# Quaternion attention's norms: one f32 product, or two rounded products of the squares' high and low parts

## The edit

For batches 1 to 3 the squares' sum is split on DVE into a rounded copy `SQH` (fp32r) and the rest `SQL` (fp32r), and PE takes two fp32r matmuls with a rounded copy `SQMR` of the 0/1 matrix in place of one f32 matmul. Batch 0 keeps the f32 product. `SQH` lies where `N2` lies, `SQL` where the squares lie. `SQMR` is one 128x128 copy, made with the other constants.

```diff
@@ -2342,7 +2342,7 @@
             self.WR[nm] = c.place(f"WR{nm}", [128, 2, 256], F32R, at=c.top)
         self.WH = {nm: pt(f"WH{nm}", [128, 2, 256], F32R) for nm in "qkv"}
         self.BVO = pt("BVO", [128, 2, 256])
-        self.SQM = pt("SQM", [128, 128])
+        self.SQM, self.SQMR = pt("SQM", [128, 128]), pt("SQMR", [128, 128], F32R)
         small = pt("C1", [128, 64])
         self.SGM = small[:, 0:8].rearrange("p (a b) -> p a b", a=2)
         self.SGB = small[:, 8:16].rearrange("p (a b) -> p a b", a=2)
@@ -2406,7 +2406,9 @@
 
             self.ready(w, "qk", "vo")
             for nm in "qkv":
-                ins = e.tensor_copy(self.WH[nm][:, :, :], self.W[nm][:, :, :])
+                e.tensor_copy(self.WH[nm][:, :, :], self.W[nm][:, :, :])
+            self.ready(w, "sign")
+            ins = e.tensor_copy(self.SQMR[:, :], self.SQM[:, :])
             ins.then_inc(*p.one("dv"))
             w.wait_ge(*p.mine())
             for nm in "qkv":
@@ -2557,7 +2559,10 @@
         self.QLR = [c.place(f"QLR{k}", [128, 2, 1024], F32R, at=c.at + 8192 * k) for k in range(2)]
         self.QL = [pl(f"QL{k}", [128, 2, 1024]) for k in range(2)]
         self.PT = [pl(f"PT{k}", [128, 2, 1024], F32R) for k in range(2)]
-        self.N2, ZS = pl("N2", [128, 2, 1024]), pl("ZS", [128, 2048])
+        self.SQH = c.place("SQH", [128, 2, 1024], F32R, at=c.at)
+        self.N2 = pl("N2", [128, 2, 1024])
+        self.SQL = c.place("SQL", [128, 2, 1024], F32R, at=c.at)
+        ZS = pl("ZS", [128, 2048])
         self.ZB = ZS[:, :].rearrange("p (i d) -> p i d", d=256)
         self.SQ = ZS[:, :].rearrange("p (x t) -> p x t", x=2)
         self.HB = pl("HB", [128, 2, 1024], F32R)
@@ -2813,9 +2818,6 @@
 
         return slice(512 * it[5], 512 * it[5] + 512) if len(it) > 5 else slice(0, 1024)
 
-    def squares(self, b):
-        return self.SQ if b else self.SQ0
-
     def low(self, b):
 
         return self.PT[1] if b else self.HL0
@@ -2852,9 +2854,15 @@
             ins.then_inc(*p.one("pp"))
         elif k == "nn":
             b, x, h = it[2:]
-            self.k.ready(w, "sign")
+            hs = slice(512 * h, 512 * h + 512)
+            self.k.ready(w, "sign", "split")
             w.wait_ge(*p.at("sqv", ("sq", n, b, x, h)))
-            mm(self.pb(it), self.k.SQM[:, :], self.squares(b)[:, x, 512 * h:512 * h + 512]).then_inc(*p.one("pp"))
+            if b:
+                mm(self.pb(it), self.k.SQMR[:, :], self.SQH[:, x, hs], True, False)
+                ins = mm(self.pb(it), self.k.SQMR[:, :], self.SQL[:, x, hs], False, True)
+            else:
+                ins = mm(self.pb(it), self.k.SQM[:, :], self.SQ0[:, x, hs])
+            ins.then_inc(*p.one("pp"))
         elif k == "sta":
 
             x, jj, h = it[2:]
@@ -3071,7 +3079,7 @@
         elif k == "sq":
             b, x, h = it[2:]
             hs = slice(512 * h, 512 * h + 512)
-            a, t = self.squares(b)[:, x, hs], self.N2[:, x, hs]
+            a, t = (self.SQ if b else self.SQ0)[:, x, hs], self.N2[:, x, hs]
             if b:
                 w.wait_ge(*p.at("pp", ("ht", n, b, 1, 1)))
             else:
@@ -3081,7 +3089,14 @@
             e.tensor_tensor(a, self.QL[x][:, 0, hs], self.QL[x][:, 0, hs], ALU.mult)
             e.tensor_tensor(t, self.QL[x][:, 1, hs], self.QL[x][:, 1, hs], ALU.mult).then_inc(*p.one("dv"))
             w.wait_ge(*p.mine())
-            e.tensor_tensor(a, a, t, ALU.add).then_inc(*p.one("sqv"))
+            e.tensor_tensor(a, a, t, ALU.add).then_inc(*p.one("dv" if b else "sqv"))
+            if b:
+
+                high = self.SQH[:, x, hs]
+                w.wait_ge(*p.mine())
+                e.tensor_copy(high, a).then_inc(*p.one("dv"))
+                w.wait_ge(*p.mine())
+                e.tensor_tensor(self.SQL[:, x, hs], a, high.bitcast(F32), ALU.subtract).then_inc(*p.one("sqv"))
         elif k == "vv":
             b, i2 = it[2:]
             v4 = self.V[b % 2][:, 0:2176].rearrange("p (t h e) -> p t h e", t=8, e=17)
```

## The computation

```python
def quat_norm(q, eps=1e-06):
    r, i, j, k = jnp.split(q, 4, axis=-1)
    n = jnp.sqrt(r * r + i * i + j * j + k * k + eps)
    return jnp.concatenate([r / n, i / n, j / n, k / n], axis=-1)
...
q = quat_norm(quat_linear(x, qW, qb))
k = quat_norm(quat_linear(x, kW, kb))
v = quat_linear(x, vW, vb)
...
scores = jnp.einsum('bthd,bshd->bhts', q_, k_) * scale
scores = scores + jnp.mean(jnp.sin(J[:T])) * 0.1
attn = jax.nn.softmax(scores, axis=-1)
```

## The kernel as it stood

| what | value |
|---|---|
| time, median of 3 runs | 3164.16 us (3163.05 to 3164.63) |
| profiled execution: its time, its span | 3163.37 us, 3161.6 us |
| busy, whole span: PE, DVE, ACT | 2783.9, 1845.2, 1622.3 us |
| attention's loop, 2243 to 2860 us: busy PE, DVE, ACT of 617 us | 603.92, 283.36, 504.29 us |
| granted PE clock in eight of ten stretches of the loop | 1.00 of full speed |
| records of the norms' product, batches 1 to 3 | 24, median 645 ns |
| records of the norms' product, batch 0 | 8, median 630 ns |

### One profiled run, no edit

How to read it: one execution, slowest core, us unless ns; L and a number is a source line. 1 busy time by engine, 2 the same in 40 slices (tenths; PEclk the granted TensorE clock), 3 DMA queues, 4 the chain that set the end, 5 groups by cost and what they waited for, 6 DMA issues and landing times.

```text
span 3161.6 us, 53206 instructions
## 1 busy us (share of the span) xinstructions
PE 2783.9 (88%) x21527; PEld 2175.7 (69%) x21527; DVE 1845.2 (58%) x3824; ACT 1622.3 (51%) x2482; POOL 594.4 (19%) x554
## 2 busy tenths in 40 slices
PE   7958999997999979579999983997899999994998
PEld 5746999996677757469999962897433444332898
DVE  7623555557877676235555567887644364436786
ACT  4412555543443344124555441665688777891565
POOL 0071021213000000620121235643100000001343
PEclk9978999999999989789999995998999999996999
DMA  5122334323000021223342343576342252512675
GB/s 174 54 91 65 109 83 99 82 72 97 2 2 2 3 51 48 95 66 100 81 100 75 86 138 98 161 191 160 94 118 53 52 120 54 120 34 101 176 190 136
DMA packets 241668, 287.23 MB, mean 91 GB/s; under 512 B 31082, under 2 KB 218662, under 8 KB 241422
## 3 DMA queue, kind: packets, MB, share of 16 engines
q1 hardware_dynamic: 204990, 225.97, 25.0%
q0 software_dynamic: 34848, 56.28, 8.9%
q10 hardware_dynamic: 1584, 1.57, 0.2%
HBM read 204.72 MB, written 87.93 MB: 93 GB/s over the span
## 4 chain that ended last, share of the span: by engine, by line
PE 68%; DVE 13%; issue 8%; ACT 3%; POOL 3%; DMA 2%; another core or an unknown queue 2%; DVEq 0%; SPq 0%; POOLq 0%; ACTq 0%
PE PS L161 15%; PE PS L162 14%; PE PS L163 14%; PE PS L2831 14%; PE PS L971 6%; DVE SM L178 1%; POOL xa_scratch L2283 1%; ACT FW L507 1%; POOL GR L2268 1%; DVE FW L585 1%; ACT Z L550 1%; DMA GR<-xn_scratch,SM 1%; DVE PROD L577 1%; PE PS L468 1%
## 5 line engine op out<-in xcount | busy, mean ns | idle before, releaser
L161 PE MATMUL PS<-FH,FW 128*128 128x366 f32 (+1 forms) x1408 | 512.8, 364 | 62.2 <-issue 47.4
L2978 ACT ACTIVATE P<-PS 128x1024 f32<-128x1024 f32 x512 | 487.6, 1041 | 105.9 <-PE PS L2831 103.6
L162 PE MATMUL PS<-FH,FW 128*128 128x366 f32 (+1 forms) x1408 | 505.1, 359 | 16.5 <-issue 16.3
L163 PE MATMUL PS<-FH,FW 128*128 128x366 f32 (+1 forms) x1408 | 502.3, 357 | 19.0 <-issue 19.0
L501 ACT ACTIVATE FHH<-PROD 128x366 fp32r<-128x366 f32 (+1 forms) x352 | 195.3, 555 | 536.8 <-DVE PROD L577 518.1
L577 DVE TENSOR_TENSOR PROD<-SIL,PS 128x366 f32<-128x366 f32 (+1 forms) x352 | 207.1, 588 | 292.7 <-PE PS L163 179.6
L161 PE MATMUL PS<-FW,FHH 128*122 128x256 f32 (+1 forms) x1184 | 339.5, 287 | 6.7 <-issue 5.2
L162 PE MATMUL PS<-FW,FHH 128*122 128x256 f32 (+1 forms) x1184 | 334.8, 283 | 8.6 <-issue 8.5
L163 PE MATMUL PS<-FW,FHH 128*122 128x256 f32 (+1 forms) x1184 | 334.0, 282 | 7.8 <-issue 7.8
L580 DVE TENSOR_TENSOR FHH<-PROD,FHH 128x366 fp32r<-128x366 f32 (+1 forms) x352 | 210.0, 597 | 218.7 <-ACT FHH L501 214.0
L161 PEld LDWEIGHTS PS<-FH,FW 128*128 128x128 f32 x1408 | 269.5, 191 | 92.4 <-issue 57.6
(11 more groups left out here) (449 smaller groups left out, 5544.1 us busy)
## 6 DMA issues: line engine op xcount, KB each, us to landing
WS<-L_ffn_w_dram SPq DMA_DIRECT2D x256, 256.0 KB
WST<-L_ffn_W_dram SPq DMA_DIRECT2D x168, 256.0 KB
S<-parts_scratch SPq DMA_DIRECT2D x60, 384.0 KB, 8.2
parts_scratch<-PT SPq DMA_DIRECT2D x28, 512.0 KB, 3.7
Z<-xe_scratch POOLq DMA_DIRECT2D x14, 777.8 KB, 8.2
WST<-L_ffn_W1s_dram SPq DMA_DIRECT2D x40, 256.0 KB
WST<-L_ffn_W3s_dram SPq DMA_DIRECT2D x40, 256.0 KB
WST<-L_ffn_W2s_dram SPq DMA_DIRECT2D x40, 256.0 KB
```

What stands on the lines that cost most here:

```text
L161: e.matmul(o, lh, rh, start=start, stop=False, skip_group_check=True)
L162: e.matmul(o, ll, rh, start=False, stop=False, skip_group_check=True)
L163: return e.matmul(o, lh, rl, start=False, stop=stop, skip_group_check=True)
L2978: e.activation(self.PR[K % 3][:, 2 * jj:2 * jj + 2, :].rearrange("p a b -> p (a b)"), c.pair(2 * ((2 * K + jj) % 3)), ACT.Exp, scale=0.25) ...
```

## Expected

PE was taken to bound the quaternion attention's loop, busy 604 of 617 us. 4.9 us saved, about 4 us given back in new waits and a constant copy off the path made about 1 us faster: 3163.2 us, range 3159.0 to 3166.5.

## Timing with the edit

Change in run time: +0.15%.

The changed kernel takes 3170.25 us (median of 25 runs, 3164.89 to 3174.39) against 3165.19 us for the kernel before (25 runs, 3159.43 to 3170.79). The ratio is 1.0015, with a 95% interval of 1.0009 to 1.0021: slower by about 5 us, between 2.8 and 6.6 us by the interval (0.0009 and 0.0021 of 3165.19). The forecast was 3163.2 us with an upper bound of 3166.5 us.

A forecast was written before the change was run, and what follows sets the result against it.

The forecast's parts named there:

- What PE saves: Attention loop, products with the 0/1 matrix: 0.41 us less for each of 12, 4.9 us, nearly all on the path.
- What the DVE work takes: DVE, each square sum: a 0.4 us cast and a 0.6 to 0.7 us subtraction, 12.6 us in all, mostly idle time.
- What is given back: DVE behind the squares: about half the sums delay an output copy or read-out, 0.2 to 1.0 us each, 4 us.
- The other side as it was named: Attention loop: each second square sum delays copies or read-outs by 1.05 us, exponentials hide savings; 6 lost, 2 won, 3168 us.

## Afterwards

### Why the prediction was wrong

**The main cause of the outcome.** The changed kernel is slower because the cast and the subtraction stand directly behind the squares on DVE, an engine that works in order. They push what follows there back by 1.18 us, once for each of the 12 square sets (the squares and their sum for 512 columns of q or k, four sets in each of batches 1 to 3): the output copy that the next product with v waits for, and read-outs of the one spare PSUM bank. PE, which most turns of the attention loop end on, then waits. With the DVE work alone (f32 product kept) the kernel took 3174.38 us against 3165.4 us, 9.0 us more. With the two rounded matmuls alone it took 3161.17 us, 4.2 us less. The two together make 4.8 us, and the whole change took 3170.25 us against 3165.19 us, 5.1 us more. In the traces the waits make PE late by 8.6 us and the shorter products give back 4.7 us.

**What PE saves: right.** The prediction took 0.41 us for each of 12 products, 4.9 us together, nearly all on the path. Measured were 0.39 us each, 4.68 us, all kept in the trace of the kernel with the matmuls alone. ACT's exponentials did not hide any of it.

**What the DVE work takes: nearly right.** The prediction had 1.05 us for each square set. It is 1.18 us: the cast took 0.43 us and the subtraction 0.69 us, and each now waits for the result of the one before, so the sum is followed after 0.72 us and not after 0.61 us as by an independent copy. The page "VectorE: DVE Perf Modes" of the Trainium skill, section "Mode 2×_2P", says that a copy may read one tensor through both read ports, which an operation of two tensors can't. The trace agrees in the direction: the copy of 512 elements took 0.43 us, the subtraction of as many 0.69 us.

**What is given back: the step that failed.** The prediction said that about half of the square sums have a neighbour on DVE that PE waits for, at 0.2 to 1.0 us each, and put 4 us on it. The traces show 10 of 12, at 0.43 to 1.18 us, 8.6 us together. The kind of wait was right; the number was 10 and not about 6, and the mean size 0.87 us and not about 0.67 us. In batch 1 two of four square sets hold PE (1.08 and 0.86 us), the half that the prediction took for all. In batches 2 and 3 all eight do, 3.2 and 3.5 us. Behind two of the eight stands an output copy (1.18 and 1.15 us), and behind the other six, with 4.4 us, a read-out of the next layer's gate: in these batches the gate runs beside the preparation, its transposes and products take the same spare bank, and their read-outs (`HR`, `TT`) stand on DVE right behind the squares. No such read-out stands behind the squares of batch 1. With all 10 neighbours counted at what they measured, the sum would have been 4.7 us won against about 8.6 us lost, 4 us slower, which lies inside the measured 2.8 to 6.6 us.

**The other side as it was named: right in its first half.** The prediction's way to a slower kernel was that delayed output copies and read-outs cost 6 us, against 2 us won because ACT's exponentials hide the shorter products. Its waits came, and more of them. The hiding didn't, and so its 4 us of loss is near the measured one in part by luck.

**That place and not amount decides** was shown by running the same cast and subtraction one preparation step later: 3162.14 us, and new waits of 1.9 us in place of 8.6 us, with DVE work of the same size.

**The constant part** (one 128x128 copy and tiles shifted by 512 bytes) is no cause: alone it gives 3166.6 us against 3165.4 us, interval 0.9995 to 1.0013, and adds nothing to the loop while batches 1 to 3 are prepared.

**The clock** is no cause either. The trace of the kernel after has 1.50 us more in batch 2 from a stretch at half the PE clock, but over all recorded runs the mean granted clock was 0.9409 for the kernel after (27 runs) and 0.9405 for the kernel before (31 runs), each to about 0.0003. One more such stretch in each run would lower it by about 0.0005 (an estimate from some 3 us at half clock in 3165 us).

**What stays open.** 8.6 less 4.7 us is 3.9 us, and the medians differ by 5.06 us. The measured interval of 2.8 to 6.6 us holds both, so nothing more has to be explained, but an effect of the order of 1 us outside the loop is not excluded.

### What to carry to other kernels

When work is moved from the bound engine to one with slack, read what stands behind the new instructions in that engine's order, for every repetition: the price is the delay of the next thing that the bound engine waits for, less the slack it had, and not the busy time (here a delay of 1.18 us cost 0.43 to 1.18 us at ten places and nothing at two). Repetitions of a loop that look alike may have different neighbours. Here the first of three batches held PE at two of four places and the others at all of theirs. If the new work has time until its own user runs, put it behind the read-outs that free a shared buffer. That alone took 8.6 us of waits to 1.9 us.

### What the runs showed of the hardware

After short waits PE's clock may fall to the lower of its two levels, 1.2 GHz, for some 3 us. It does so in some executions and not in others with the same wait (waits of 1.3 to 2.0 us in these traces). The windows of the kernel after at the first square set of batch 2: stretch, length, busy time (and instructions) of PE, PEld, DVE, ACT and POOL, then the granted clock as a share of 2.4 GHz, DMA share and GB/s.

```profile
2466.00:2468.00 2.00, 0.83 (x6) 0.30 (x4) 1.90 (x4) 1.92 (x3) 0.00 (x0) 1.00 0.00 0
2468.00:2470.00 2.00, 1.17 (x8) 0.16 (x8) 1.43 (x4) 0.58 (x1) 0.00 (x0) 0.87 0.04 8
2470.00:2472.00 2.00, 2.00 (x12) 1.22 (x8) 0.68 (x2) 0.00 (x0) 0.00 (x0) 0.50 0.21 66
2472.00:2474.00 2.00, 2.00 (x12) 0.60 (x11) 0.00 (x0) 1.94 (x2) 0.00 (x0) 0.78 0.00 0
```

PE was busy 0.83 and 1.17 us of 2 us, then ran at 0.50. The wait in it, for the output copy, is 1.99 us. The trace of the kernel with the DVE work alone has the same wait of 1.99 us there, PE busy 1.19 and 0.82 us of 2 us, and the clock stays at 1.00. The same is seen without any change of work: PE waits 1.69 us for a subtraction on DVE near 2601 us in the kernel before, and near 2603 us in the kernel with only the constant part. The timeline rows of the two:

```profile
2601.01 0.66 PE L2841 MATMUL PS<-IDENT,ZS 128*128 128x128 f32 x4 [1.69 <-DVE PT L3061]
```

```profile
2602.73 0.66 PE L2843 MATMUL PS<-IDENT,ZS 128*128 128x128 f32 x4 [1.69 <-DVE PT L3065]
```

The window behind each, in the same order:

```profile
2604.00:2606.00 2.00, 2.00 (x5) 1.54 (x6) 1.75 (x5) 0.08 (x1) 0.00 (x0) 0.50 0.97 156
```

```profile
2604.00:2606.00 2.00, 1.66 (x13) 0.66 (x12) 1.93 (x5) 1.80 (x2) 0.00 (x0) 1.00 1.05 178
```

Ahead of batch 1 PE waits 1.26 us in all six traces (between 2260 and 2264 us): the clock fell behind it in five of them and not in that of the kernel before. One such stretch costs 1.0 to 1.5 us, by how far one trace falls behind another across it, so a comparison of single traces needs it taken out before a loss of a few microseconds is given to the change. The page "TensorE: Matmul & The Clock Gate" of the Trainium skill, section "HAM oscillation — how this bites in real kernels", describes waits for DMA behind which the clock is back at the lower level. These rows agree in kind. The waits here are for DVE and shorter than those of the page's example, and the same wait does it in one execution and not in the next.
